# The output rows of a wide f16 compare: one run, or 49 rows at a pitch of 16

### Which function is being tuned?

```python
# layer 0: typed messages, summed by destination
msg = sum over r of where(rel_type == r, x[src] @ rel_emb[r], 0) * edge_weight
x = layernorm(x + segment_sum(msg, dst))
# layer 1: attention messages, a GRU cell, batch norm
att = sigmoid(x[src] @ W_att[:d] + x[dst] @ W_att[d:] + b_att)
aggregated = segment_sum((x[src] @ W_msg + b_msg) * att, dst)
h_new = gru(aggregated, x)
x = layernorm(x + batchnorm(h_new))
```

### Which lines change?

The ring of `key_hot` gets a row for each of the 49 blocks with a pitch of 16 f16 columns. The compare writes `TILE_WIDTH[t]` columns of each row; its input is one run of `key_iota`, as before. The count matmul reads the rows at that pitch. The ring grows from 686 to 784 columns a slot. Values, operations and waits are the same.

```diff
+KEY_PITCH = max(TILE_WIDTH) + 2
...
-        space = sb("space", [P, 14732])
+        space = sb("space", [P, 15270])
...
-        key_hot = part(HOT_SLOTS * KEYS // 2).bitcast(F16).rearrange("p (s n) -> p s n", s=HOT_SLOTS)
+        key_hot = part(HOT_SLOTS * BLOCKS * KEY_PITCH // 2).bitcast(F16)\
+            .rearrange("p (s h w) -> p s h w", s=HOT_SLOTS, w=KEY_PITCH)
...
-                    keys = slice(c * BANK_BLOCKS * width, (c * BANK_BLOCKS + blocks) * width)
...
-                        key_hot[:, slot, keys].rearrange("p (h w) -> p h w", h=blocks),
+                        key_hot[:, slot, c * BANK_BLOCKS:c * BANK_BLOCKS + blocks, 0:width],
...
-                    v.tensor_scalar(key_hot[:, slot, cols], key_iota[:, cols], word(of_pair, n, 0, t), None, ALU.is_equal)
+                    v.tensor_scalar(key_hot[:, slot, :, 0:TILE_WIDTH[t]], key_iota[:, cols], word(of_pair, n, 0, t), None, ALU.is_equal)
```

### Where does the old version spend its time?

The page is one execution under the profiler, slowest core; times in us unless marked ns, Lnnn a source line. Parts: engine busy times, 40 slices in busy tenths (PEclk is TensorE's granted clock), DMA queues, the critical chain, the costliest instruction groups (busy, mean ns, idle before and its releaser), DMA issues. The chain is left out here.

```text
span 2408.3 us, 43127 instructions
## 1 busy us (share of the span) xinstructions
PE 2012.2 (84%) x13511; PEld 1472.9 (61%) x13511; DVE 1926.3 (80%) x6615; ACT 1223.6 (51%) x2430; POOL 1592.9 (66%) x1621
## 2 busy tenths in 40 slices
PE   2877778778787888988889898989889998989996
PEld 2666666666666666666656666666656655545555
DVE  6877778769697898978778888989888776867766
ACT  2333434335364555555355555555656564657545
POOL 4777777777777777777777777767767777730000
PEclk9888889889899999999899999999999999999998
DMA  5544434345354555555455556556565655554401
GB/s 114 165 130 120 138 112 138 118 117 146 110 147 129 151 145 158 144 145 146 116 159 142 153 136 160 142 141 166 140 159 153 146 140 136 151 127 127 105 1 54
DMA packets 433039, 320.56 MB, mean 133 GB/s; under 512 B 268061, under 2 KB 380017, under 8 KB 432182
## 3 DMA queue, kind: packets, MB, share of 16 engines
q1 hardware_dynamic: 377334, 209.34, 31.1%
q0 software_dynamic: 51584, 105.75, 17.7%
q10 hardware_dynamic: 3892, 2.71, 0.6%
HBM read 214.17 MB, written 103.47 MB: 132 GB/s over the span
## 5 line engine op out<-in xcount | busy, mean ns | idle before, releaser
L730 POOL DMA_INDIRECT space<-in_x,index x1612 | 1591.4, 987 | 545.2 <-issue 477.7
L1020 PE MATMUL psum<-space 128*128 128x182 f16 (+9 forms) x6448 | 840.1, 248 | 156.2 <-DVE space L1374 108.2
L1020 PEld LDWEIGHTS psum<-space 128*128 128x128 f16 x6448 | 587.3, 110 | 471.9 <-issue 192.2
L1039 PE MATMUL psum<-space 128*128 128x112 f32 (+4 forms) x3224 | 675.9, 304 | 141.9 <-DMA space<-in_x,index 141.1
L1095 PE MATMUL psum<-factors,messages 128*128 128x481 f32 (+1 forms) x1568 | 752.3, 580 | 22.3 <-DVE factors L1396 20.7
L1373 DVE TENSOR_SCALAR space<-key_iota,hot_words 128x686 f16<-128x686 f16 (+4 forms) x1548 | 590.6, 382 | 140.0 <-PE psum L1020 139.8
L804 ACT ACTIVATE space<-psum 128x481 f16<-128x481 f32 (+1 forms) x808 | 438.1, 548 | 499.8 <-PE psum L1020 489.1
L1039 PEld LDWEIGHTS psum<-space 128*128 128x128 f32 x3224 | 554.8, 216 | 219.0 <-DMA space<-in_x,index 163.3
L1396 DVE TENSOR_TENSOR factors<-psum,counts_in 128x481 f32<-128x481 f32 (+1 forms) x784 | 485.0, 637 | 102.0 <-ACT psum L838 52.7
L838 ACT ACTIVATE psum<-wide,messages 128x481 f32<-128x481 f32 (+1 forms) x784 | 492.8, 648 | 103.2 <-DVE factors L1396 100.7
L1357 DVE TENSOR_SCALAR space<-iota,select_words 128x112 f32<-128x112 f32 (+4 forms) x1548 | 498.1, 341 | 0.0
(11 more groups left out here) (152 smaller groups left out, 871.3 us busy)
## 6 DMA issues: line engine op xcount, KB each, us to landing
count_table<-space SPq DMA_DIRECT2D x202, 453.2 KB
counts_in<-count_table SPq DMA_DIRECT2D x51, 841.8 KB
counts_in<-count_table SPq DMA_DIRECT2D x90, 360.8 KB
space<-in_x,index POOLq DMA_INDIRECT x1612
counts_in<-count_table SPq DMA_DIRECT2D x14, 481.0 KB
counts_in<-count_table SPq DMA_DIRECT2D x7, 453.2 KB
x_table<-xt_ring SPq DMA_DIRECT2D x49, 64.0 KB, 1.6
space<-x_table SPq DMA_DIRECT2D x1, 3136.0 KB, 11.9
```

The lines of the kernel that those rows point to most:

```text
L730: pool.indirect_dma_start(out=gathered[:, s, t, :], out_offset=None, in_=x, in_offset=bass.IndirectOffsetOnAxis(ap=index[:, tile:tile + 1] ...
L1020: last = nc.tensor.matmul(to[:, 0:blocks, TILE_START[t]:TILE_START[t] + width], lo_hot[:, slot, :], key_hot[:, slot, keys].rearrange("p (h ...
L1039: nc.tensor.matmul(to[:, :, TILE_START[t]:TILE_START[t] + width], gathered[:, s, t, :], select[:, n % SELECT_SLOTS, 0:RELS * width].rearra ...
```

### How long did it take before?

| what | value |
| --- | --- |
| three timed runs | 2405.13, 2412.5, 2414.67 us, median 2412.5 us |
| profiled execution | 2410.34 us, its span 2408.3 us |
| TensorE matmul busy | 2012.2 us (84%) |
| VectorE busy | 1926.3 us (80%) |
| GpSimd busy | 1592.9 us (66%) |
| ScalarE busy | 1223.6 us (51%) |
| granted TensorE clock | 0.941 of full speed |

### Faster or slower?

The kernel now needs 3.8% more time.

| what | before | after |
| --- | --- | --- |
| median of the timed runs | 2413.59 us (4 runs) | 2505.41 us (4 runs, 2500.94 to 2508.05) |
| ratio | | 1.0382, 95% interval 1.0348 to 1.0417 |
| span of the profiled execution | 2408.3 us | 2505.8 us |
| VectorE busy | 1926.3 us | 2138.6 us |
| GpSimd busy | 1592.9 us | 1534.8 us |

The kernel became 92 us slower. The instruction counts are the same on every engine. Every line number in the kernel after is one or two higher: L1373 is now L1374, L1374 is L1375, L730 is L732.

The account below looks back on a forecast made before the run. GpSimd's gathers were taken to set the pace; of 258 us added VectorE work, the part not absorbed was put at 65 to 145 us over six stretches. Taken near the lower end: 2470 us, range 2400 to 2560.

Parts of the forecast that it names:

- The rate: VectorE's wide compares: 49 separate rows written at half rate, adding 160 ns to each of 1612 compares, 258 us in all.
- TensorE's reads at the pitch: Count matmul on TensorE: reads the same columns in rows and should cost the same.
- Who sets the pace: GpSimd issues gathers nearly back to back, 229.75 us busy in a stretch of 300; VectorE does not set the pace.
- this filling up of the idle time: VectorE, 300 to 1800 us: 42 us added to some 250 per 300; at 94% busy 311 us, at 90% 324.
- The forecast's own sum: Six stretches of 300 us, each lengthened to 311 to 324 us: 65 to 145 us more.
- the wait on the count ring: VectorE's wait for count matmuls to free a slot shrinks when VectorE is later; reason for a value near the lower end.
- The strongest way to the other side: GpSimd less disturbed, VectorE absorbs its cost: 47 ns less on some 1400 gathers gives 2347 us; chance of faster 0.13.

### Why was the prediction right in its direction and too low in its size?

**The main cause.** The wide compare lost its fastest rate because its output has 49 rows while its input has one run, a different count. It went from 382 to 524 ns. Writing 50 rows from the same one run brought the time back to 2417.5 us (before 2413.0), and reading and writing 49 rows alike to 2413.9 us. The lost time is VectorE's time after about 800 us. With one more fast compare per tile from there on, and no row written slowly, the kernel took 2517.4 us. With 50 rows in the first 96 groups and 49 in the others it took 2519.5 us.

**The rate: right.** The forecast took the rate to halve and 160 ns more per compare, 258 us in all. The time per element went from 0.27 to 0.52 ns and the mean rose by 142 ns, 229 us in all, so this term was some 13% too high. The Trainium skill, "VectorE: DVE Perf Modes", section "What auto-detection actually checks", asks for outermost counts that are both even or equal. The runs agree in all three cases: 49 against 686 slow (559 ns), 50 against 700 fast (404 ns), 49 against 49 fast (401 ns).

**TensorE's reads at the pitch: right.** The forecast gave them no cost. With 49 rows on both sides TensorE still reads at the pitch, and the time, 2413.9 us, is that of the kernel before within noise.

**Who sets the pace: right early, failed late.** The forecast said that GpSimd's gathers set the pace throughout, that VectorE's idle time would take up the new work until it was 90 to 94% busy, and that what does not fit stretches all six stretches of 300 us alike. The step that failed is this filling up of the idle time. Before about 800 us it worked better than forecast: from 200 to 800 us VectorE went from 468.75 to 562.13 busy us of 600, that is 94%, and nothing was lost. Later VectorE's idle time did not shrink. From the 801st to the 1600th gather, the same ones in both kernels, the kernel took 1153.8 us in place of 1044.6. VectorE was busy 958 us in place of 864, so 83% in both kernels, and idle 196 us in place of 181. The added work came out at the end in full. Counted over the whole kernel, the 844 compares of the last 106 groups brought 142 ns each, some 120 us, and slowing them as well, on top of those of the first 96 groups, cost 117 us (2505.4 less 2388.3).

The idle time there is not slack. In the fixed order VectorE (`scale`) waits for sigmoids of ScalarE, TensorE (`multiply`) for what VectorE made of them and the counts, and VectorE again for the finished products; each is also held up by what stands ahead of it on its engine. So an added instruction on VectorE moves the others too. Three waits over those 800 gathers show it, in us, times and longest: TensorE's for the compares, VectorE's for the finished products, GpSimd's for the sum matmul that frees a gather slot. The kernel before:

```profile
PE psum L1020 <- DVE space L1374: 60.3, 105, 1.3
DVE wide L1408 <- PE psum L1095: 66.3, 53, 3.5
POOL space L730 <- PE psum L1039: 35.5, 34, 4.5
```

The kernel after:

```profile
PE psum L1021 <- DVE space L1375: 105.1, 160, 1.4
DVE wide L1409 <- PE psum L1096: 82.1, 51, 4.2
POOL space L732 <- PE psum L1040: 172.2, 66, 6.1
```

**The size.** The kernel lost 92 us. The forecast's own sum gave 65 to 145 us, and then it took 57 us, below the lower end, because the wait on the count ring would shrink, with no number for it. That wait did shrink, but mostly where nothing was lost: from 85 to 18 us between 300 and 900 us, from 15 to 9 us between 900 and 1800. That 92 lies within the sum is partly luck: the sum had an even loss over all six stretches, and the kernel had a gain early and a larger loss late.

**The strongest way to the other side: real, but small and early only.** The forecast said that gathers could lose 47 ns each and gave the whole run to it, 66 us. In the early stretch they did shorten, from 999 to 947 ns, and the kernel was 19 gathers ahead after 600 us. With 49-row compares in the first 96 groups alone, and fast 50-row ones behind, the kernel took 2388.3 us, 25 us *less* than before. An additional fast compare per tile in the same groups gave no such gain (2430.8 us, gathers of 1019 ns). So the change is a gain of about 25 us up to 800 us, and a loss of about 117 us after it.

### What carries over to other kernels?

Give the two sides of a one-source VectorE instruction such as this f16 compare the same number of outer rows, or even numbers: one padding row turned 559 ns back into 404. A busy share of 80% does not say whether the other 20% is slack: ask for each stage which engine has no gaps, and count a marker instruction such as the gathers per stage before and after. Then compare the same markers and not the same microseconds: from 800 to 1900 us a gather took 168 ns longer, over the same 800 gathers 136 ns. Where stages have different limits, one edit can gain in one and lose in another, and then applying it to a range of groups (here the first 96 of 202) keeps only the gain.

### What was not expected of the hardware?

- Gathers on GpSimd take 947 ns (200 to 700 us) when the wide compare is slow, although the f32 `select` compare and the narrow f16 compare run as before beside it; they take 999 ns when it is fast, and 1019 ns with one more fast compare. The Trainium skill, "SBUF — State Buffer", section "Who interferes with whom", has GpSimd and a VectorE instruction in a two-port mode exclude each other, whoever issues first for its whole instruction. The 999 and 1019 ns agree. The 947 ns are no more than the 948 ns of the kernel before once most of its compares had ended (1800 to 2100 us), so the two compares that the change leaves alone left no mark on them. Why only the wide one does, for its length or for its place beside the others, was not tried.
- Odd row widths cost something at either rate. 49 rows of 11 (539 elements) took 514 ns, 5 ns more than 49 rows of 12 (588 elements, 509 ns); 50 rows of 11 took 401 ns, near the 404 ns of 50 rows of 14. With 49 rows on both sides the 539 elements took 401 ns too, and that kernel's time is the one of before (2413.9 us), so this doesn't explain the 0.3% that the kernel with 50 rows is over it. Its cause is open.
- TensorE's granted clock between 800 and 1900 us was 0.96 of full speed before and 0.92 in all three kernels with more VectorE work there (the change, 49 rows late, an additional compare late). Over the 801st to the 1600th gather it was 0.96 before and 0.93 after, and TensorE was busy 933 us before and 994 us after with nearly the same matmuls (5668 and 5758). The clock is lower where TensorE waits more for VectorE's compares (105 us in place of 60). Whether the slower matmuls are a part of the 109 us lost there, or fill time in which TensorE would have waited, was not separated.
